# Routing weights of the experts sent through DRAM, and the second layer's tails of two pairs put on four quarters of TensorE

## What was changed

The routing weights are turned to rows as before, in full precision, but with 8 rows in place of 40 (no high and low part). SyncE writes the rows to DRAM and reads each expert's row back on 64 partitions, eight transfers for each image and chunk, into the buffer that held the attention's exponentials. `mains` and `tails` replace `down`: the pairs alternate between PSUM banks 6 and 7, odd pairs have their tails' rows exchanged, and the tails of two pairs are issued together, but for the last two pairs of image 1. The buffer `hh` grows from two groups to four. The tile `masked` of the attention's maxima moves onto two buffers that are free then.

```diff
-        bw = sb("bw", [128, 2, 448])
+        bw = [pt[:, i, :, :] for i in range(OWN)]
...
-        hh = sb("hh", [128, 2, 3, 448])
+        hh = sb("hh", [128, 4, 3, 448])
... SyncE
             for i in range(OWN):
+                for c in range(2):
+                    sp.wait_ge(S["wts_saved"], 2 * i + c + 1)
+                    sp.dma_start(wts_rows[i, c, :, 0:width(c)], wts[i][:, tok_cols(c)]).then_inc(S["wts_out"], 16)
+                    sp.wait_ge(S["wts_out"], 16 * (2 * i + c + 1))
+                    if i == 0 and c == 0:
+                        sp.wait_ge(S["pv_ps"], 11 * OWN)
+                    for p in range(PAIRS):
+                        for at in range(2):
+                            sp.dma_start(bw[i][64 * at:64 * at + 64, p, tok_cols(c)],
+                                         wts_rows[i, c, 2 * p + at:2 * p + at + 1, 0:width(c)].partition_broadcast(64)
+                                         ).then_inc(S[f"bw_in{i}{c}"], 16)
... TensorE
-                def down(g):
-
-                    c, p = g // 4, g % 4
-                    w = width(c)
-                    if g >= 1:
-                        pe.wait_ge(S["bw_saved"], 8 * j + g)
-                    else:
-                        pe.wait_ge(S["wts_ready"], 2 * j + 2)
+                def mains(g):
+
+                    c, p, G = g // 4, g % 4, 8 * j + g
+                    if G >= 2:
+                        pe.wait_ge(S["z_ready"], G - 1)
+                    elif G == 0:
                         pe.wait_ge(S["den_log"], 2 * OWN)
-                    mm(P[:, 7, 0:w], selp[:, p, :], wts[j][:, tok_cols(c)], start=True,
-                       stop=True).then_inc(S["bw_ps"], 1)
-
-                    pe.wait_ge(S["hh_ready"], 24 * j + 3 * g + 3)
...
+                    pe.wait_ge(S["hh_ready"], 3 * G + 2)
                     for e in range(2):
...
+                        mm(P[64 * e:64 * e + 64, 6 + p % 2, 0:width(c)], w2[:, 3 * p + e, :], hh[:, G % 4, e, 0:width(c)],
+                           start=True, stop=False)
+
+                def tails(pairs):
+
+                    for g in pairs:
+                        c, p, G = g // 4, g % 4, 8 * j + g
+                        pe.wait_ge(S["hh_ready"], 3 * G + 3)
+                    for g in pairs:
+                        c, p, G = g // 4, g % 4, 8 * j + g
+                        for e in range(2):
+                            r = tail_row(p, e)
+                            last = mm(P[64 * e:64 * e + 64, 6 + p % 2, 0:width(c)], w2[r:r + TAIL, 3 * p + 2, :],
+                                      hh[r:r + TAIL, G % 4, 2, 0:width(c)], start=False, stop=True)
+                        last.then_inc(S["y_ps"], 1)
...
-                        down(n // 3 - 1)
+                        g = n // 3 - 1
+                        mains(g)
+                        if 8 * j + g >= 14:
+                            tails((g,))
+                        elif g % 2:
+                            tails((g - 1, g))
... ScalarE
-                        copy(bw[:, g % 2, 0:w], P[:, 7, 0:w]).then_inc(S["bw_saved"], 1)
... VectorE
-                low_parts(wts[i], wth, C_LOW32, SPREAD_BANK[i], "wth_ready", "wts_ready", i)
...
+                def weighted(g):
...
+                    dve.wait_ge(S["y_ps"], G + 1)
+                    if p == 0:
+                        dve.wait_ge(S[f"bw_in{j}{c}"], 16 * NE)
+                    if G >= 2:
+                        dve.wait_ge(S["z_added"], G - 1)
+                    V.tensor_tensor(zz[:, g % 2, 0:w], bw[j][:, p, cols], P[:, 6 + p % 2, 0:w],
+                                    ALU.mult).then_inc(S["z_ready"], 1)
...
+                    after_tails, one_later = n // 3 - 1, n // 3 - 2
                     if n % 3 == 2 and n > 2:
...
+                        if 8 * j + after_tails >= 14:
+                            weighted(after_tails)
+                        elif after_tails % 2:
+                            weighted(after_tails - 1)
+                    if n % 3 == 0 and n > 6 and one_later % 2 and 8 * j + one_later < 14:
+                        weighted(one_later)
...
+def tail_row(p, e):
+
+    return 64 * ((p + e) % 2)
```

More of the change, by code:

```diff
@@ L89 @@
 C_SELL = C_SELH + 3 * 128
-C_PAIR = C_SELL + 3 * 128
-C_DEN = C_PAIR + PAIRS * 128
+C_DEN = C_SELL + 3 * 128
 C_FOLD = C_DEN + 128
 C_LOW64 = C_FOLD + 64
-C_LOW32 = C_LOW64 + 1
-C_MAXROW = C_LOW32 + 1
+C_MAXROW = C_LOW64 + 1
 C_RANK = C_MAXROW + NH
@@ L115, in shape_constants @@
             c[src, (C_SELL if low else C_SELH) + out * 128 + r] = 1
[L116 to L120, removed]
     for r in range(128):
@@ L124, in shape_constants @@
     c[64:, C_LOW64] = -1
-    c[32:64, C_LOW32] = -1
     for h in range(NH):
@@ L175, in vit_block @@
         sel = sb("sel", [128, 6, 128], F32R)
-        selp = sb("selp", [40, PAIRS, 128], F32R)
-        masked = sb("masked", [TP, 2, STRIP])
         ident = con[:, C_ID:C_ID + 128]
@@ L222, in vit_block @@
         mx2 = each("mx2", [TP, NT - 4, NH])
-        wts = each("wts", [40, TOK], F32R)
+        wts = each("wts", [NE, TOK])
+        wts_rows = nc.dram_tensor("wts_rows", [OWN, 2, NE, 448], F32, kind="Internal").ap()
         rt = sb("rt", [TP, 8, NT, NE])
-        wt = sb("wt", [TP, NT, 40])
+        wt = sb("wt", [TP, NT, NE])
         first_room = ExitStack()
@@ L261, in vit_block @@
         sq2 = sb("sq2", rows)
+        masked = [yn[0:TP, 0:STRIP], sq2[:].rearrange("p t f -> p (t f)")]
         xd2 = sb("xd2", [TP, NT, 2, D])
@@ L264, in vit_block @@
         xmh = sb("xmh", [128, TOK], F32R)
-        wth = xmh[0:40, :]
         early_room = ExitStack()
@@ L444, in vit_block @@
             "wt_ps": "PE: the same turned to rows",
-            "wth_ready": "ACT: their high part",
-            "wts_ready": "DVE: high | low parts",
+            "wts_saved": "ACT: a chunk of those rows in SBUF",
+            "wts_out": "sync: a chunk of those rows in DRAM",
+            **{f"bw_in{i}{c}": f"sync: one expert's row of chunk {c} of image {i} on its 64 partitions"
+               for i in range(OWN) for c in range(2)},
             "h1_ps": "PE: w1 products of a block",
@@ L451, in vit_block @@
             "hh_ready": "DVE: silu times w3 products",
-            "bw_ps": "PE: a pair's routing weights on its rows",
-            "bw_saved": "ACT: the same in SBUF",
             "y_ps": "PE: w2 products of a pair",
@@ L507, in vit_block @@
         block = ctx.enter_context(nc.Block())
-        D_AFTER, D_ROUTER = 2, 23
+        D_AFTER, D_ROUTER = 2, 22
         SPLIT = [(rraw[:], wr[:, 0:NB], wr[:, NB:], 1)]
@@ L539, in _ @@
             for i in range(OWN):
+                for c in range(2):
[9 more added lines that the diff above has]
+                                         ).then_inc(S[f"bw_in{i}{c}"], 16)
+            for i in range(OWN):
                 for c, (t0, t1) in enumerate(CHUNKS):
@@ L553, in _ @@
                               (own[D:, :], 1.0)]
-            settings = [(ln_bias[:, 0:1], EPS_RMS * EPS_LN), (ln_bias[:, 1:2], EPS_LN), (xs_rows[0][:, :, 0:1], 1.0), (xs_rows[1][:, :, 0:1], 1.0), (wt[:], 0.0)]
+            settings = [(ln_bias[:, 0:1], EPS_RMS * EPS_LN), (ln_bias[:, 1:2], EPS_LN), (xs_rows[0][:, :, 0:1], 1.0), (xs_rows[1][:, :, 0:1], 1.0)]
             for i in range(OWN):
@@ L1074, in after @@
                 pe.wait_ge(S["yn_ready"], 2 * i + 2)
-                if i:
-                    pe.wait_ge(S["wts_ready"], 2)
                 tiled(b, lambda t: yn[:, t * TP:(t + 1) * TP], wo[:], S["wo_ps"])
@@ L1099, in spread @@
                 pe.wait_ge(S["wt_ready"], i + 1)
-                transposes(lambda t: wt[:, t, :], 40, SPREAD_BANK[i], S["wt_ps"])
+                transposes(lambda t: wt[:, t, :], NE, SPREAD_BANK[i], S["wt_ps"])
                 yield
@@ L1121, in up @@
                             if not j:
-                                pe.wait_ge(S["wts_ready"], 2)
+                                pe.wait_ge(S["wts_saved"], 2)
                             else:
@@ L1129, in up @@
                         last.then_inc(S[ready], 1)
-                def down(g):
-                    c, p = g // 4, g % 4
-                    w = width(c)
-                    if g >= 1:
-                        pe.wait_ge(S["bw_saved"], 8 * j + g)
-                    else:
-                        pe.wait_ge(S["wts_ready"], 2 * j + 2)
-                        pe.wait_ge(S["den_log"], 2 * OWN)
-                    mm(P[:, 7, 0:w], selp[:, p, :], wts[j][:, tok_cols(c)], start=True,
-                       stop=True).then_inc(S["bw_ps"], 1)
-                    pe.wait_ge(S["hh_ready"], 24 * j + 3 * g + 3)
[L1144 to L1147, removed]
-                    for e in range(2):
[L1149 to L1154, removed]
@@ L1171, in finish @@
                     else:
-                        pe.wait_ge(S["wts_ready"], 2 * OWN)
+                        pe.wait_ge(S["wts_saved"], 2 * OWN)
                     for t in range(t0, t1):
```

(33 more changed lines are left out.)

## The computation

```python
flat = _rmsnorm(x, ln2_w).reshape(-1, Cx)
probs = jax.nn.softmax(flat @ router_w.T, axis=-1)
tp, ti = jax.lax.top_k(probs, TOPK)                      # TOPK = 2 of NE = 8
tp = tp / (jnp.sum(tp, axis=-1, keepdims=True) + 1e-09)
weights = jnp.sum(tp[..., None] * jax.nn.one_hot(ti, NE, dtype=flat.dtype), axis=1)
out = jnp.zeros_like(flat)
for e in range(NE):                                      # w1, w3: 170 x 64; w2: 64 x 170
    hh = jax.nn.silu(flat @ w1[e].T) * (flat @ w3[e].T)
    out = out + weights[:, e:e + 1] * (hh @ w2[e].T)
return x + out.reshape(Bx, Tx, Cx)
```

## Where the time went without the edit

| | before |
|---|---|
| time, median of 3 runs | 334.69 us (334.01 to 337.33) |
| profiled execution, its own time | 334.54 us |
| span of its slowest core | 332.8 us (all: 327.9 to 332.8) |
| TensorE matmul busy | 285.6 us (86%) |
| VectorE busy | 214.8 us (65%) |
| ScalarE busy | 190.2 us (57%) |
| GpSimd busy | 43.4 us (13%) |

### Profiler output for the unedited kernel

The page is one execution under the profiler, slowest core; times in us unless marked ns, Lnnn a source line. Parts: engine busy times, 40 slices in busy tenths (PEclk is TensorE's granted clock), DMA queues, the critical chain, the costliest instruction groups (busy, mean ns, idle before and its releaser), DMA issues.

```text
span 332.8 us, 8989 instructions; the slowest of 8 cores (327.9 to 332.8 us)
## 1 busy us (share of the span) xinstructions
PE 285.6 (86%) x3772; PEld 174.2 (52%) x3772; DVE 214.8 (65%) x503; ACT 190.2 (57%) x361; POOL 43.4 (13%) x66
## 2 busy tenths in 40 slices
PE   2787679999999997697879889998969997999996
PEld 1233236666676665523666445545446654575563
DVE  2245846788888887455889678655655569555552
ACT  1399786577777665138647236667672573435441
POOL 8000300000000000050020020124102111211211
PEclk9999779999999999969959699999995999999999
DMA  6999000000000000000000000000000000010000
GB/s 154 294 274 202 19 1 5 4 4 4 4 4 4 5 5 4 2 0 2 0 1 2 0 0 3 0 0 2 1 3 0 1 2 0 0 26 0 0 16 12
DMA packets 4377, 8.81 MB, mean 26 GB/s; under 512 B 2512, under 2 KB 3152, under 8 KB 4208
## 3 DMA queue, kind: packets, MB, share of 16 engines
q1 hardware_dynamic: 4336, 8.23, 10.1%
HBM read 7.82 MB, written 0.40 MB: 25 GB/s over the span
## 4 chain that ended last, share of the span: by engine, by line
PE 63%; DVE 18%; ACT 8%; issue 6%; DMA 3%; POOL 1%; SPq 0%; DVEq 0%; ACTq 0%
PE P L1127 11%; PE P L776 7%; PE P L720 6%; PE P L996 5%; PE P L763 4%; PE P L714 4%; PE P L1149 4%; PE P L1152 4%; DMA x1f<-in_patches 3%; DVE dz_rows L1585 3%; PE P L1049 3%; DVE dsum L1548 3%; PE P L877 2%; PE P L1036 2%; PE P L699 2%
## 5 line engine op out<-in xcount | busy, mean ns | idle before, releaser
L1454 ACT ACTIVATE su<-P 128x448 f32<-128x448 f32 (+3 forms) x48 | 23.8, 498 | 37.9 <-PE P L1127 35.9
L1127 PE MATMUL P<-xm,wmh 128*128 128x448 f32 (+3 forms) x96 | 36.3, 381 | 3.4 <-DVE hh L1848 1.7
L1402 ACT ACTIVATE pt<-P 112x672 f32<-112x672 f32 (+3 forms) x44 | 27.2, 644 | 20.0 <-PE P L1036 19.5
L1848 DVE TENSOR_TENSOR hh<-su,P 128x448 f32<-128x448 f32 (+3 forms) x48 | 26.5, 561 | 11.6 <-ACT su L1454 10.1
L1127 PE MATMUL P<-xm,wml 128*128 128x448 f32 (+3 forms) x96 | 33.3, 349 | 0.0
L996 PE MATMUL P<-kx,qx 128*112 128x336 f32 (+4 forms) x80 | 27.6, 392 | 4.4 <-DVE mx L1729 2.4
L1729 DVE CUSTOM_DVE_ANT_0 masked<-P,con 112x336 f32<-112x336 f32 (+5 forms) x56 | 25.2, 470 | 7.9 <-PE P L996 7.3
L1205 ACT ACTIVATE si<-P,fraw 128x512 f32<-128x512 f32 (+1 forms) x26 | 17.4, 670 | 21.2 <-PE P L714 21.2
L776 PEld LDWEIGHTS P<-dz_rows,xs_rows 64*64 64x64 f32 x784 | 21.3, 133 | 10.4 <-DVE dz_rows L1585 10.4
L1127 PEld LDWEIGHTS P<-xm,wmh 128*128 128x128 f32 (+1 forms) x96 | 18.0, 187 | 15.7 <-issue 9.5
L776 PE MATMUL P<-dz_rows,xs_rows 64*64 64x128 f32 x784 | 24.4, 272 | 1.0 <-DVE dz_rows L1585 1.0
(11 more groups left out here) (232 smaller groups left out, 642.0 us busy)
## 6 DMA issues: line engine op xcount, KB each, us to landing
x1f<-in_patches SPq DMA_DIRECT2D x2, 768.0 KB, 12.3
mraw<-in_w SPq DMA_DIRECT2D x2, 724.0 KB, 18.7
con<-in_con SPq DMA_DIRECT2D x1, 991.0 KB, 14.8
x1f<-in_patches SPq DMA_DIRECT2D x1, 832.0 KB, 13.6
rope<-in_rope SPq DMA_DIRECT2D x1, 588.0 KB, 15.7
x1f<-in_patches SPq DMA_DIRECT2D x1, 512.0 KB, 9.8
own<-in_own SPq DMA_DIRECT2D x1, 392.0 KB, 11.0
w<-in_w SPq DMA_DIRECT2D x1, 384.0 KB, 18.7
```

What stands on the lines that cost most here:

```text
L1127: last = mm(P[0:m, b + n % 2, 0:width(c)], w[:, o:o + m], xm[j][:, tok_cols(c)], start=(w is wmh), stop=(w is wml))
L1402: nc.scalar.activation(pt[0:TP, (11 * i + n) % 2, 2 * hp:2 * hp + 2, q0:q1], P[0:TP, b:b + 2, unread:unread + q1 - q0], ACT.Exp, scale=flo ...
L1454: nc.scalar.activation(su[0:r, n % 2, 0:w], P[0:r, 2 + n % 2, 0:w], ACT.Silu).then_inc(S["silu_done"], 1)
L1848: V.tensor_tensor(hh[0:r, g % 2, m % 3, 0:w], su[0:r, m % 2, 0:w], P[0:r, 4 + m % 2, 0:w], ALU.mult).then_inc(S["hh_ready"], 1)
```

## Forecast, written ahead of the run

TensorE was taken to bound the experts' stage. From 334.7 us the prediction took 6.0, 5.6 and 1.5 us, added back 1.5 us, and got 323.1: forecast 323 us, range 319 to 329.

## Measured

The kernel now needs 2.7% less time.

| | before | after |
|---|---|---|
| time, median of 4 runs | 334.35 us (332.38 to 337.33) | 325.5 us (324.59 to 327.14) |
| ratio after to before | | 0.9732 (95% interval 0.9687 to 0.9776) |
| span of the slowest core | 332.8 us | 322.7 us |
| TensorE matmul busy | 285.6 us | 277.1 us |

A forecast was written before the change was run, and what follows sets the result against it.

The forecast's parts named there:

- That TensorE's stream was the limit there: Experts' stage, 248 to 330 us: TensorE, busy all 20.00 us in 293 to 313 us, sets the pace.
- the three gains: Experts' stage: weight-spreading products gone, 6.0 us; tails on four quarters, 5.6 us; mains not waiting for VectorE, about 1.5 us.
- The products that spread the routing weights: Experts' stage: eight of 0.40 us (448 tokens) and eight of 0.35 us (336) leave TensorE, 6.0 us saved.
- The tails of two pairs on four quarters: Experts' second layer: seven couples each save one pair's time, 4 x 0.90 and 3 x 0.68, 5.6 us.
- The mains no longer behind the last product of VectorE: Last pair, at the end and between the images: mains stop waiting for the tail's product, about 1.5 us saved.
- The round trip through DRAM off the path: Routing weights: the trip starts when rows are saved, well before the first product with them, so no time expected.
- the way to a slower kernel: 32 broadcasts land late, VectorE holds back the multiplies, four times about 5 us, giving 341 us; chance of slower 0.05.
- The give-back of 1.5 us for VectorE's two products in a row and image 1's routing: After each couple VectorE gets two products in a row and shares image 1's routing chain: 1.5 us taken back.

## Afterwards

### Why the prediction was right, and which term was too small

The kernel got faster, from 334.35 to 325.5 us, inside the range of 319 to 329 us and 2.5 us above the 323 us forecast. The main cause is the one that was named: TensorE sets the pace of the experts' stage, and two kinds of products left its stream. The stage, from the first product of the experts' first layer to the end, went from 88.0 to 78.85 us. With most of image 1's routing left out, so that TensorE hardly waits, issuing two pairs' tails together was worth 5.4 us of the stage, and the weights through DRAM, with the mains ahead of the last product, 6.1 us. These two figures are taken between cores whose granted clock near the start of the stage was the same, 0.50.

- That TensorE's stream was the limit there: right. With the two top-2 rounds of image 1's routing left out of both kernels, the stage shrank by about 11.4 us on cores of equal clock, and the three gains were forecast as 6.0 + 5.6 + 1.5 = 13.1 us.
- The products that spread the routing weights, 6.0 us: right in what left TensorE (0.40 us at 448 tokens and 0.35 us at 336, eight times each). With weights through DRAM but each pair's tails by themselves, the stage was 4.8 us shorter than before; with image 1's routing cut short in both, 6.1 us. Both figures hold the mains' earlier place too, so that they stand against 6.0 + 1.5.
- The tails of two pairs on four quarters, 5.6 us: right. Eight instructions took 0.91 us where four had taken 0.90 us. Issuing each pair's tails by themselves again made the kernel 329.63 us, and the stage 4.35 us longer; with the routing cut short, 5.4 us on cores of equal clock. The Trainium skill ("TensorEngine Tiling (Array Packing)", section "Key Properties") says that different tiles can load weights and multiply in parallel; the 0.91 us agree.
- The mains no longer behind the last product of VectorE, 1.5 us: right in the order, too large in the price. At the end only the tails, 0.78 us, follow that product, where 0.79 us of mains came first before. But the mains are still computed: moving them gains only the time that TensorE idled. Before, the last pair's product for the weights, already counted in the 6.0 us, ran in that wait, and TensorE idled 0.42 us at the end and 0.43 us between the images. So this term was worth at most about 0.85 us beside the first; no run prices it alone.
- The round trip through DRAM off the path: right. Eight broadcasts took 4.9 to 5.4 us to issue and each landed about 3 us later, 7 us ahead of the first use in image 0's first chunk and 5 us in image 1's, where the room is least, and VectorE's multiplies waited for no transfer. So the way to a slower kernel, about 5 us of wait for late weights in each of four chunks, did not come.
- The give-back of 1.5 us for VectorE's two products in a row and image 1's routing: the mis-sized term. With the three gains as forecast it came to about 4 us (13.1, less 9.15 by the stage). The place was right, the size was not. The two rounds of image 1's routing cost about 4.1 us of the stage in the change and 1.7 us before, so about 2.4 us are the change's own. Some 0.65 us is the price of the mains counted too high, and about 1 us stays unattributed.

By the timelines the 2.4 us came about so. TensorE's first-layer products wait for VectorE while the routing's small instructions sit between VectorE's products. Two multiplies by the weights now come close together (270.36 and 273.02 us; before, 268.60 and 274.33 us), each sets off a sum on GpSimd at once, and beside each of the two sums a routing instruction took 1.19 us in place of 0.22 us; before, there was one such. TensorE waited 1.78 and 0.90 us, and its clock in 266 to 282 us was 0.89 or 0.79 on seven of the eight cores, where before it was 1.00 on five. The waits weigh more than the clock: the one core of the change whose clock stayed at 1.00 there had a stage of 78.3 us, and the five that had started the stage at the same clock and fell to 0.89 had 78.8 to 79.0. Cutting the two sums to 8 columns brought the two instructions to 0.26 us, kept the clock at 1.00 on all cores, and took 2.5 us from the stage, to 321.72 and 322.21 us in all; that much again is what the forecast lacks, though the kernel before has one of the two long instructions too. The pairing, which brings the second long instruction, is not all of it: with each pair's tails by themselves the two rounds cost 3.0 us already, 1.3 us more than before, at one long instruction. What makes this part was not separated; the clock there was 0.89 or 0.79 on all eight cores.

### What to carry to other kernels

Work that leaves the limiting engine pays in full only while the next engine keeps up: after summing what leaves, look in the timeline for the stretch where the second engine is fullest (here 12.58 of 16 us on VectorE before the change), and price the give-back there, not as an average. When a piece of work is moved into a wait, count only the time that the engine idles in it, and see whether a piece that leaves had filled it already (here 0.42 us was idle, where 0.79 us was counted). When two products of one engine are moved close together, follow what each sets off on a third engine, as a sum on GpSimd can hold up an unrelated small instruction of VectorE (here 1.19 us in place of 0.22 us). A broadcast through DRAM can replace a product by a selection matrix when its use is far enough behind: here about 10 us from the issue of the write to the last row on its partitions.

### What the runs showed of the hardware

- A VectorE instruction on 112 x 56 elements with both inputs in SBUF took 1.19 us beside a GpSimd sum of 1.13 us, and 0.26 us beside one of 0.20 us. VectorE's product `hh`, with one input in PSUM, kept its 0.62 us for 448 tokens at 287.69 us, beside two sums that ran from 287.13 us for 1.91 us. The Trainium skill ("SBUF — State Buffer", section "Who interferes with whom") says that a VectorE instruction with two SBUF inputs contends with a GpSimd instruction that reads SBUF, and one with at most one SBUF input does not; these rows agree.
- TensorE's clock fell to half, the 1.2 GHz level, after waits of 1.78 and 0.90 us: products of 336 tokens started 0.28 us apart in place of 0.15 us, until about 279 us. The waits alone do not decide it: after 1.78 and 0.89 us on core 0 of the same execution it stayed at 1.00 (3.02 us of idle time in 266 to 282 us), and with 1.75 us, in the kernel before, it stayed at 1.00 on five cores and was 0.89 on three. With 1.19 to 1.36 us of idle time in that stretch (the small sums), or 0.08 to 0.23 us (the short routing), it stayed at 1.00 on all cores.
- The clock at the start of the stage differed between cores of one execution. In the kernel before with the short routing, the output projection's 14 products (L699) took 2.53 us on core 1, where the stage was 86.3 us, and 1.35 us on core 2, where it was 83.5 us. The granted clock in 6 to 10 us after the start of the stage was 0.50 on the first and 1.00 on the second. A part of the change is therefore priced between cores of equal clock, and to about a microsecond.
